# The scan's decay moves to one PSUM buffer, with three work banks and a new item order

**Profile.** One profiled execution on the slowest core, in us unless ns is written; L12 is line 12 of the kernel. 1 busy time (PEld: TensorE's weight loads), 2 busy tenths in 40 slices (PEclk: granted clock), 3 DMA queues, 4 the chain that ended last, 5 costly groups with the idle time before them and its releaser, 6 DMA issues.

```text
span 558.9 us, 5817 instructions
## 1 busy us (share of the span) xinstructions
PE 367.7 (66%) x1654; PEld 240.4 (43%) x1654; DVE 495.3 (89%) x550; ACT 285.2 (51%) x556; POOL 344.8 (62%) x178
## 2 busy tenths in 40 slices
PE   4898924575774566798357656678744889494462
PEld 2474312332241322455235455566621677384332
DVE  3459899999999999999999999995976889988975
ACT  2849783538524836555644443346713746364131
POOL 3000045565846458489967786458794899888673
PEclk9999967687976888989757789689958869798795
DMA  8700201110201111111190465555618477786032
GB/s 234 222 1 1 79 19 38 38 56 20 59 19 38 38 34 38 42 39 38 56 307 21 148 188 162 162 153 175 241 56 262 132 222 244 220 273 209 19 85 61
DMA packets 42095, 62.16 MB, mean 111 GB/s; under 512 B 4688, under 2 KB 26448, under 8 KB 42064
## 3 DMA queue, kind: packets, MB, share of 16 engines
q1 hardware_dynamic: 39648, 56.97, 32.7%
q0 software_dynamic: 2048, 4.20, 2.4%
q10 hardware_dynamic: 368, 0.63, 0.6%
HBM read 52.47 MB, written 9.31 MB: 111 GB/s over the span
## 4 chain that ended last, share of the span: by engine, by line
POOL 23%; DVE 21%; issue 18%; PE 3%; DMA 2%; SPq 1%; POOLq 0%; ACT 0%; DVEq 0%
POOL ring L498 10%; DVE ring L1227 8%; POOL sq L521 4%; POOL uv L521 3%; POOL slot_in L510 3%; POOL ring L383 3%; DVE ring L1214 3%; DMA slot_out<-region 2%; PE p_y L895 1%; DVE u L1179 1%; DVE cmp_a L961 1%; PE work L838 1%; DVE X L1047 1%; DVE cmp_a L1267 1%; DMA uv<-slot_out,pos 0%
## 5 line engine op out<-in xcount | busy, mean ns | idle before, releaser
L498 POOL TENSOR_TENSOR ring<-ring,cs 128x1024 f32<-128x1024 f32 x64 | 191.1, 3001 | 178.8 <-DVE ring L1227 178.7
L1227 DVE TENSOR_TENSOR_SCAN ring<-decay,ring 128x1024 f32<-128x1024 f32 x64 | 185.4, 2920 | 0.4
L895 PE MATMUL p_y<-ring,ident 128*128 128x512 f32 x128 | 75.5, 730 | 39.2 <-POOL ring L383 23.9
L699 ACT ACTIVATE decay<-delta,neg_a 128x511 f32<-128x511 f32 x128 | 84.3, 719 | 14.7 <-DVE ring L1227 12.0
L1214 DVE TENSOR_TENSOR ring<-du,p_b 128x1024 f32<-128x1024 f32 x64 | 76.4, 1210 | 3.4 <-PE p_b L880 2.9
L543 ACT ACT_TABLE_LOAD x40 | 51.3, 1283 | 48.4 <-DVE sq L1297 14.1
L383 POOL TENSOR_TENSOR ring<-ring 128x1024 f32<-128x1024 f32 x24 | 62.0, 2597 | 0.4
L895 PEld LDWEIGHTS p_y<-ring,ident 128*128 128x128 f32 x128 | 28.3, 237 | 73.7 <-POOL ring L383 28.8
L510 POOL DMA_INDIRECT slot_in<-XN,pos x32 | 43.8, 1370 | 15.7 <-issue 8.4
L880 PE MATMUL p_b<-bcs,pick_state 96*128 96x512 bf16 x64 | 27.5, 445 | 32.0 <-DVE ring L1214 32.0
L714 ACT ACTIVATE region<-work,region 128x128 f32<-128x128 f32 x108 | 30.6, 372 | 35.0 <-PE work L929 35.0
(11 more groups left out here) (180 smaller groups left out, 669.2 us busy)
## 6 DMA issues: line engine op xcount, KB each, us to landing
cs<-c_rows SPq DMA_DIRECT2D x64, 256.0 KB, 3.3
region<-experts SPq DMA_DIRECT2D x27, 578.0 KB, 4.8
early<-experts SPq DMA_DIRECT2D x19, 578.0 KB, 4.6
slot_in<-region SPq DMA_DIRECT2D x2, 1472.0 KB, 16.0
region<-slot_in SPq DMA_DIRECT2D x46, 64.0 KB, 3.8
slot_out<-region SPq DMA_DIRECT2D x46, 64.0 KB
X<-x SPq DMA_DIRECT2D x4, 256.0 KB, 9.5
out<-X SPq DMA_DIRECT2D x4, 256.0 KB, 2.3
```

The costliest lines, as they stand in the source:

```text
L498: pool.tensor_tensor(ring[:, g % N_RING], ring[:, g % N_RING], c, ALU.mult)\
L699: ins = act.activation(decay[:, g % N_DA, h, 1:S], delta[:, i % 2, h, 1:S], ACT.Exp, scale=neg_a[:, h, n:n + 1])
L895: ins = pe.matmul(p_y[h][:, :], ident[:, :], ring[:, g % N_RING, h, :], start=(n <= 1 and (i in PAIRED or n == 0)), stop=(n == NS - 1))
L1227: dve.tensor_tensor_scan(flat, decay[:, g % N_DA].rearrange("p h t -> p (h t)"), flat, 0.0, ALU.mult, ALU.add).then_inc(state_ready, 1)
```

**Timings so far.**

- median of 3 runs (lowest to highest): 560.63 us (559.55 to 561.1)
- span of the profiled execution: 558.9 us
- busy: DVE, PE, POOL, ACT: 495.3, 367.7, 344.8, 285.2 us
- first and last start of a scan: 73.6 and 521.0 us
- DVE busy in 75 to 270 us (195 us): 192.4 us, 30 scans started
- DVE busy in 370 to 470 us (100 us): 78.4 us, 13 scans started
- DVE busy in 470 to 528 us (58 us): 54.2 us, 10 scans started, which took 37.45 us

**Reference program.**

```python
dA = jnp.exp(delta[..., None] * A)                 # A = -exp(A_log)
dBu = delta[..., None] * Bm[:, :, None, :] * u[..., None]
def step(h, inp):
    dA_t, dBu_t, C_t = inp
    h = dA_t * h + dBu_t
    y = jnp.einsum('bdn,bn->bd', h, C_t)
    return (h, y)
```

**Modification.**

`decay` was three buffers in SBUF and is now one buffer in PSUM, written by ACT as before. A bank holds 512 floats for each partition, so it takes two banks. They come from `p_b` (one buffer instead of two) and from the work banks (three instead of four). ACT may now write decay g only when scan g-1 is done, where it was g-3; the spread of B for g waits for drive g-1, where it was g-2. The zero columns are set by DVE. Two waits of the second routing are made stricter to fit the new order. The items of `SCHEDULE` stand in a new order; none is added or dropped.

```diff
-stats.0.0 norm.0.0 xt.0.0 stats.0.1 stats.0.2 u0.0.0 norm.0.1 norm.0.2 v0.0.0 base.0 sh_gate.0 u0.0.1 v0.0.1
...
-slot_h.45 slot_y.44 slot_y.45 sum.3.9 sum.3.10 gather.2.0 sum.3.11 sum.3.12 mix.0 mix.1 done.0 sum.3.13 sum.3.14
-gate1.3.1 sum.3.15 done.1 mix.2 scan_out.3 wo1.2 gather.3.0 done.2 wo1.3 mix.3 done.3
+stats.0.0 norm.0.0 xt.0.0 stats.0.1 u0.0.0 v0.0.0 norm.0.1 base.0 u0.0.1 xt.0.1 v0.0.1 sh_gate.0 score.0.0
...
+attn.1.0 xproj.0 dt.0.0 pick.0.0.0 dt.0.1 pick.0.0.1 attn.1.1 count0 softplus.0 wout.1 cast.0.0 sum.0.0 x1.1
+step.0.0 score.2.0 cast.0.1 step.0.1 cast.0.2 step.0.2 cast.0.3 sh_gate.2 stats.1.1 step.0.3 cast.0.4 gate1.0.1
...
+slot_t.45 step.3.14 slot_y.42 cast.3.15 slot_h.44 slot_y.43 step.3.15 slot_h.45 slot_y.44 slot_y.45 sum.3.8
+sum.3.9 sum.3.10 mix.0 mix.1 wo1.2 sum.3.11 sum.3.12 gather.2.0 gather.3.0 sum.3.13 gate1.3.1 sum.3.14 done.0
+sum.3.15 done.1 mix.2 scan_out.3 done.2 mix.3 wo1.3 done.3
...
-BANKS = 4
-N_SET, N_MADE = 15, 7
+BANKS = 3
+N_SET, N_MADE = 14, 7
...
-        N_DA, N_CS, N_RING = 3, 4, 8
-        decay = sb("decay", [P, N_DA, HV, S])
+        N_CS, N_RING = 4, 8
...
-        p_b = [ctx.enter_context(nc.psum_tensor(f"p_b{n}", [P, S], F32)) for n in range(2)]
+        p_b = ctx.enter_context(nc.psum_tensor("p_b", [P, S], F32))
+        decay = ctx.enter_context(nc.psum_tensor("decay", [P, HV, S], F32))
...
                     table(EXP_LN)
                     if n == 0:
                         act.wait_ge(du_ready, i + 1)
-                    if g >= N_DA:
-                        act.wait_ge(state_ready, g - N_DA + 1)
+                    if g >= 1:
+                        act.wait_ge(state_ready, g)
...
-                        ins = act.activation(decay[:, g % N_DA, h, 1:S], delta[:, i % 2, h, 1:S], ACT.Exp,
+                        ins = act.activation(decay[:, h, 1:S], delta[:, i % 2, h, 1:S], ACT.Exp,
                                              scale=neg_a[:, h, n:n + 1])
...
-                    if g >= 2:
-                        pe.wait_ge(drive_ready, g - 1)
-                    pe.matmul(p_b[g % 2][:, :], pick_state[:, n:n + 1].broadcast_to([3 * 2 * NS, P]),
+                    if g >= 1:
+                        pe.wait_ge(drive_ready, g)
+                    pe.matmul(p_b[:, :], pick_state[:, n:n + 1].broadcast_to([3 * 2 * NS, P]),
...
                 elif kind == "count1":
+                    pe.wait_ge(picked_ready, item[1] + 2)
...
+            dve.memset(decay[:, :, 0:1], 0.0).then_inc(zeroed, 1)
...
-                            wait_filled(dve, ("count1", g - 1))
+                            wait_filled(dve, ("rank1", g - 1), ("count1", g - 1))
...
                     dve.tensor_tensor(ring[:, g % N_RING], du[:, i % 2],
-                                      p_b[g % 2][:, :].unsqueeze(1).broadcast_to([P, HV, S]), ALU.mult)\
+                                      p_b[:, :].unsqueeze(1).broadcast_to([P, HV, S]), ALU.mult)\
...
-                    dve.tensor_tensor_scan(flat, decay[:, g % N_DA].rearrange("p h t -> p (h t)"), flat, 0.0,
+                    dve.tensor_tensor_scan(flat, decay[:, :, :].rearrange("p h t -> p (h t)"), flat, 0.0,
                                            ALU.mult, ALU.add).then_inc(state_ready, 1)
```

More of the change, by code:

```diff
@@ L134 @@
-slot_h.45 slot_y.44 slot_y.45 sum.3.9 sum.3.10 gather.2.0 sum.3.11 sum.3.12 mix.0 mix.1 done.0 sum.3.13 sum.3.14
-gate1.3.1 sum.3.15 done.1 mix.2 scan_out.3 wo1.2 gather.3.0 done.2 wo1.3 mix.3 done.3
+stats.0.0 norm.0.0 xt.0.0 stats.0.1 u0.0.0 v0.0.0 norm.0.1 base.0 u0.0.1 xt.0.1 v0.0.1 sh_gate.0 score.0.0
+stats.0.2 sh_up.0 logits.0.0 score.0.1 norm.0.2 score.0.2 score.0.3 stats.0.3 norm.0.3 xt.0.2 attn.0.0 attn.0.1
+xt.0.3 base.1 logits.0.1 wout.0 sh_out.0 logits.0.2 score.1.0 x1.0 logits.0.3 u0.1.0 soft_a.0.0 stats.1.0
@@ new lines @@
+sh_gate.1 v0.1.0 v0.1.1 norm.1.0 xt.1.0 soft_b.0.0 group.0 score.1.1 sh_up.1 group.1 group.2 rank.0.0.0 u1.0.0
+u0.1.1 u1.0.1 rank.0.0.1 sh_out.1 score.1.2 score.1.3 gate1.0.0 rank.0.0.2 rank.0.0.3 u1_sig.0 rank.0.0.4 base.2
+attn.1.0 xproj.0 dt.0.0 pick.0.0.0 dt.0.1 pick.0.0.1 attn.1.1 count0 softplus.0 wout.1 cast.0.0 sum.0.0 x1.1
+step.0.0 score.2.0 cast.0.1 step.0.1 cast.0.2 step.0.2 cast.0.3 sh_gate.2 stats.1.1 step.0.3 cast.0.4 gate1.0.1
+logits.1.0 cast.0.5 score.2.1 sum.0.1 step.0.4 norm.1.1 step.0.5 cast.0.6 step.0.6 xt.1.1 cast.0.7 pair_in
@@ new lines @@
+u1.1.0 logits.1.1 u1.1.1 sum.0.2 u0.2.0 u0.2.1 sum.0.3 step.0.7 cast.0.8 score.2.2 sum.0.4 v0.2.0 sh_up.2
+cast.0.9 sum.0.5 step.0.8 u1_sig.1 cast.0.10 score.2.3 soft_a.1.0 sum.0.6 step.0.9 cast.0.11 sum.0.7 step.0.10
+step.0.11 cast.0.12 v0.2.1 soft_b.1.0 rank.1.0.0 pairs.0 base.3 sum.0.8 rank.1.0.1 xproj.1 step.0.12 attn.2.0
+attn.2.1 cast.0.13 v0.3.0 cast.0.14 dt.1.0 sum.0.9 step.0.13 pairs.1 score.3.0 dt.1.1 step.0.14 wout.2 cast.0.15
+softplus.1 gate1.1.0 sum.0.10 sh_out.2 sum.0.11 sum.0.12 cast.1.0 oct.0 x1.2 step.0.15 rank.1.0.2 score.3.1
@@ new lines @@
+cast.1.1 step.1.0 cast.1.2 cast.1.3 sum.0.13 u0.3.0 step.1.1 rank.1.0.3 u0.3.1 sum.0.14 sum.0.15 step.1.2
+step.1.3 pair_h.0 score.3.2 rank.1.0.4 sum.1.0 v0.3.1 cast.1.4 score.3.3 stats.1.2 oct.1 pick.1.0.0 scan_out.0
+attn.3.0 rank1.0 oct.2 norm.1.2 sum.1.1 sum.1.2 oct.3 count1.0 sum.1.3 gate1.1.1 route1_slots.0.0 step.1.4
+pick.1.0.1 pair_h.1 cast.1.5 wo1.0 scatter.0.0 xt.1.2 step.1.5 route1_slots.0.1 pair_h.2 cast.1.6 pair_h.3
+u1.2.0 scatter.0.1 step.1.6 pair_act.0 gate1.2.0 u1.2.1 gate1.2.1 cast.1.7 step.1.7 sh_gate.3 attn.3.1 sum.1.4
@@ new lines @@
+pair_sum.0 pair_h.4 cast.1.8 logits.1.2 pair_h.5 sum.1.5 step.1.8 u1_sig.2 sum.1.6 cast.1.9 step.1.9 pair_h.6
+cast.1.10 scatter.0.2 pair_h.7 wout.3 xproj.2 sh_up.3 sum.1.7 step.1.10 pair_act.1 cast.1.11 step.1.11
+pair_sum.1 cast.1.12 sh_out.3 x1.3 dt.2.0 dt.2.1 stats.1.3 sum.1.8 cast.1.13 sum.1.9 open.0 scatter.0.3 xt.1.3
+sum.1.10 sum.1.11 sum.1.12 step.1.12 norm.1.3 step.1.13 cast.1.14 logits.1.3 sum.1.13 soft_a.1.1 step.1.14
+soft_b.1.1 softplus.2 cast.1.15 slot_t.0 slot_t.1 slot_t.2 slot_h.0 slot_h.1 slot_t.3 step.1.15 slot_y.0
@@ new lines @@
+cast.2.0 slot_h.2 sum.1.14 slot_y.1 cast.2.1 slot_t.4 sum.1.15 step.2.0 rank.1.1.0 rank.1.1.1 step.2.1 cast.2.2
+slot_y.2 slot_t.5 rank.1.1.2 step.2.2 slot_h.3 slot_t.6 slot_h.4 cast.2.3 slot_y.3 step.2.3 slot_h.5 cast.2.4
+slot_h.6 slot_t.7 slot_y.4 step.2.4 rank.1.1.3 slot_t.8 cast.2.5 slot_h.7 step.2.5 slot_y.5 slot_y.6 slot_h.8
+slot_t.9 cast.2.6 rank.1.1.4 slot_y.7 sum.2.0 slot_t.10 slot_h.9 scan_out.1 slot_t.11 pick.1.1.0 sum.2.1
+step.2.6 cast.2.7 slot_y.8 step.2.7 slot_h.10 cast.2.8 slot_y.9 slot_y.10 slot_h.11 slot_t.12 slot_h.12 step.2.8
@@ new lines @@
+slot_t.13 sum.2.2 pick.1.1.1 wo1.1 cast.2.9 slot_t.14 rank1.1 count1.1 slot_y.11 sum.2.3 slot_h.13 sum.2.4
+sum.2.5 sum.2.6 step.2.9 slot_t.15 slot_h.14 slot_y.12 cast.2.10 slot_y.13 route1_slots.1.0 route1_slots.1.1
+sum.2.7 u1.3.0 slot_t.16 u1.3.1 sum.2.8 sum.2.9 scatter.1.0 slot_t.17 slot_h.15 scatter.1.1 sum.2.10 gate1.3.0
+slot_y.14 scatter.1.2 step.2.10 u1_sig.3 slot_y.15 cast.2.11 slot_t.18 slot_h.16 slot_h.17 step.2.11 cast.2.12
+slot_h.18 slot_y.16 scatter.1.3 slot_y.17 step.2.12 slot_t.19 slot_t.20 cast.2.13 slot_y.18 step.2.13 xproj.3
@@ new lines @@
+slot_t.21 slot_h.19 slot_t.22 slot_h.20 slot_y.19 cast.2.14 open.1 step.2.14 slot_h.21 slot_y.20 slot_y.21
+dt.3.0 cast.2.15 slot_h.22 dt.3.1 slot_y.22 sum.2.11 sum.2.12 sum.2.13 step.2.15 gather.0.0 softplus.3 slot_t.23
+slot_t.24 cast.3.0 slot_h.23 slot_h.24 slot_t.25 step.3.0 slot_y.23 cast.3.1 slot_t.26 slot_h.25 slot_y.24
+step.3.1 slot_t.27 cast.3.2 slot_y.25 step.3.2 sum.2.14 slot_h.26 slot_h.27 slot_t.28 cast.3.3 slot_t.29
+slot_y.26 cast.3.4 slot_y.27 slot_h.28 slot_h.29 sum.2.15 step.3.3 sum.3.0 slot_t.30 step.3.4 cast.3.5 slot_y.28
@@ new lines @@
+scan_out.2 slot_y.29 slot_h.30 slot_t.31 slot_h.31 sum.3.1 step.3.5 cast.3.6 slot_y.30 slot_t.32 slot_t.33
+step.3.6 slot_h.32 slot_y.31 cast.3.7 slot_h.33 slot_t.34 slot_y.32 slot_h.34 sum.3.2 slot_t.35 sum.3.3 step.3.7
+slot_y.33 gather.1.0 cast.3.8 slot_y.34 slot_t.36 step.3.8 slot_h.35 slot_h.36 slot_t.37 cast.3.9 slot_y.35
+slot_h.37 slot_t.38 sum.3.4 sum.3.5 step.3.9 cast.3.10 slot_y.36 sum.3.6 slot_t.39 step.3.10 slot_t.40 slot_h.38
+slot_y.37 cast.3.11 slot_h.39 slot_y.38 slot_t.41 slot_h.40 slot_t.42 step.3.11 cast.3.12 slot_y.39 slot_h.41
@@ L136 @@
+sum.3.7 slot_t.43 step.3.12 cast.3.13 slot_y.40 slot_h.42 step.3.13 cast.3.14 slot_t.44 slot_y.41 slot_h.43
+slot_t.45 step.3.14 slot_y.42 cast.3.15 slot_h.44 slot_y.43 step.3.15 slot_h.45 slot_y.44 slot_y.45 sum.3.8
+sum.3.9 sum.3.10 mix.0 mix.1 wo1.2 sum.3.11 sum.3.12 gather.2.0 gather.3.0 sum.3.13 gate1.3.1 sum.3.14 done.0
+sum.3.15 done.1 mix.2 scan_out.3 done.2 mix.3 wo1.3 done.3
 """
@@ L305, in build @@
         slots_zeroed = sem("slots_zeroed")
-        a_ready, a_negated = sem("a_ready"), sem("a_negated")
+        a_ready, a_negated, zeroed = sem("a_ready"), sem("a_negated"), sem("zeroed")
         filled = sem("filled")
```

(9 more changed lines are left out.)

**After the run.** The kernel now needs 9.6% less time.

| | before | after |
|---|---|---|
| median | 560.87 us | 506.12 us |
| ratio, 95% interval | | 0.9043 (0.901 to 0.9077) |
| span of the profiled execution | 558.9 us | 502.8 us |
| first start of a scan to last start | 447.4 us (73.6 to 521.0) | 391.4 us (73.3 to 464.7) |
| last start of a scan to the end | 37.9 us | 38.1 us |

The change is 54.7 us faster, four times what was predicted, and outside the range. The start and the tail are unchanged: all of it comes from the part in which scans run. In what follows, a median is that of all executions, while a ratio leaves out those over 1.5% longer than the fastest of the same kernel; only the two kernels with POOL's work left out had such executions, so these two are compared by their ratios.

The account below looks back on a forecast made before the run. The prediction took DVE to bound the kernel while scans run, idling only at the expert slots. From 560.6 us it took 30 gained and added 17 of costs: 547.6, predicted as 548 us, range 527 to 566.

Parts of the forecast that it names:

- That the scan waits for POOL, that PSUM ends it, and that 41 us leave DVE's scan time: Scans with two SBUF operands take turns with POOL's C product; with the decay in PSUM, 41 us leave DVE.
- That as much waiting leaves POOL: At POOL's products, which take turns with scans: as much waiting goes as the 41 us off DVE.
- That only 30 of the 41 us reach the end: Gain at the end: 15 us from ten scans between 470 and 528 us, 10 around 320 to 420, 5 elsewhere.
- What was to be removed, sized from the kernel before: Scan waits on DVE, from mean and median before: 64 x (2.920 - 2.283) = 41 us.
- That the one buffer costs 13 us and `p_b` and the third bank 4 more: Decay handovers left uncovered by the drive, 0.4 us in half the steps: 13 us; ACT delays and scarcer buffers: 4.
- The way to the other side, by decays that come late, at 42 us: ACT reaches most decays late; half the scans wait 1.3 us more, 42 us, time about 575; slower given 0.23.

**Why the prediction was wrong in size and right in direction.**

The cause of the outcome is the place of the decay. With everything else as in the kernel after and the decay buffer alone moved back to SBUF, the kernel took 559.47 us instead of 506.12; the kernel before, timed beside it, took 559.91. A scan that reads both operands from SBUF takes turns with POOL's multiplications and additions; one that reads its decay from PSUM does not. With POOL's work reduced to two columns for each instruction, the scans took at most 2.293 us with the decay in SBUF as well, and the place was worth 2.5 us instead of 53.4, with overlapping intervals. And each of the 49 scans over 2.6 us, in the traces of the kernel before and of the one with the buffer moved back, ended 2.15 to 2.16 us after a product or addition on POOL did.

The Trainium skill states the same rule in "SBUF — State Buffer", section "Who interferes with whom": a DVE instruction with two SBUF inputs contends with a GpSimd instruction that reads SBUF, and one with at most one SBUF input does not, outside the two-port modes. These traces agree: the drive, with one operand in PSUM, never took over 1.223 us, and the scan's longest fell from 8.482 us to 2.292.

Point by point:

- *That the scan waits for POOL, that PSUM ends it, and that 41 us leave DVE's scan time*: right. The scans went from 185.4 to 146.2 us, 39.2 less, with the median unchanged.
- *That as much waiting leaves POOL*: wrong, though the profile after seems to say it. POOL's C products went from 191.1 to 152.6 us, but the new order alone, with the decay in SBUF, brought them to 161.4. With the order fixed, moving the one buffer to PSUM took 7.1 us off them (159.7 to 152.6).
- *That only 30 of the 41 us reach the end*: wrong, and the first step that failed. With the order held fixed, the scans lost 49.7 us and the time 53.4; in the old order 28.1 and 31.2. The prediction counted 15 us for the scans between 470 and 528 us, 10 around 320 to 420 and 5 elsewhere. The trace of the kernel before has waits of 16.0 us there (in 9 scans; the tenth that it counted had begun before 470), 12.1 and 12.5. So what was discounted lay mostly elsewhere, 7.9 us of it between 75 and 270 us, where the prediction itself called DVE the bound (192.4 of 195 us busy). The waits that the sum took for absorbed by DVE's slack came back too: at the expert slots, with the new order and the decay in SBUF, one scan alone waited 9.5 us.
- *Why the end moved by slightly more than the scans' own waits* is open. By the spans of the two profiled executions with the new order, 55.9 us (558.7 - 502.8), 49.7 are scans, 2.7 DVE's other instructions and 3.5 its idle time; in the old order the spans differ by 28.8 us (593.4 - 564.6), the scans by 28.1. The granted TensorE clock was also higher with the decay in PSUM (0.869 against 0.833 of full speed, new order), and what that gave was not measured.
- *What was to be removed, sized from the kernel before*: 41 us was the old order's figure. With the new order in place, scans in SBUF wait 49.7 us (one buffer) to about 54 (three buffers: 200.0 - 64 x 2.283). The growth is in the first part of the kernel: scans that start before 320 us waited 9.9 us before and 21.9 with the new order and one buffer in SBUF. The sum priced the place within an order that the change replaces.
- *That the one buffer costs 13 us and `p_b` and the third bank 4 more*: wrong, the second step that failed. With all buffers in SBUF and the new order, the kernel took 558.02 us with the many buffers and 559.47 with the few: 1.5 us, within the uncertainty, not 17. In the kernel after, DVE waited for a decay 6.6 us in all, ten times. Behind a scan ACT took 1.30 us and the drive covered 1.20 of it, as computed (0.26 us left in a step, not 0.4), and at the other 54 of the 64 scans the trace puts no wait down to the decay.
- *The way to the other side, by decays that come late, at 42 us*: a loss of nearly that size exists in the old order, but not by that way. With the few buffers in the old order (39 of 64 casts moved behind the scan before them) the kernel took 598.12 us with the decay in SBUF, 38 us above before, and 566.96 with it in PSUM. In the latter DVE waited for a decay only 10.4 us, 19 times; its waits for expert results were 31.9 us (12.6 before) and for `p_b` 20.6 (2.9 before). That 38 is near 42 is chance.
- *The new order*, which the sum left out: alone it changed the time to 558.02 from 559.91 us, within the uncertainty of no change (0.995 to 1.0005). It did take 32.4 us off DVE's other instructions, but the scans grew by 14.6 us and DVE's idle time by 14.7. Its worth is that it can live with few buffers. The parts of the change do not add up: the order alone is worth about -2 us, the place and the few buffers in the old order with the moved casts +7, and all together -54.

So the sum should have read: 560 us, less 2 for the order, plus 1.5 for the scarcer buffers, less 53.4 for the place, about 506. That it meets the 506.12 measured is no test, since the three terms are differences between runs that start at the kernel before (559.91) and end at the kernel after. What part of the old order's 38 us falls to each buffer is open.

**What to carry to other kernels.**

When a DVE instruction's mean is well above its median and its minimum equals its median, its busy time holds waits; see whether POOL is running two-operand work at those moments. If one operand is made by ACT or PE, it can be put into PSUM. Here, in a kernel that DVE bounds, the whole of the waited time came back in both orders (53.4 us for 49.7 of scan waits, 31.2 for 28.1). Price such a change against the schedule that it comes with: fewer buffers cost 1.5 us in a list arranged for them and 38, with the moved casts, in one that was not. And compare busy times only with the order held fixed: the order alone took 32.4 us off DVE's other instructions and 29.7 off POOL's products, and the kernel was not clearly faster.

**What the runs showed that I had not expected.**

- A DVE instruction that waits for POOL is not let in between POOL's instructions: it waited 9.5 us for five of them run back to back, and was recorded as one scan of 11.76 us. Nor did starting first help: a scan that started at 263.71 us during an indirect transfer waited for the addition that POOL started at 264.27.
- POOL's indirect transfers did not stretch a scan, but were stretched by it. With POOL's products left out and nothing else changed, the transfers that started during a scan took 1.83 to 2.88 us with both scan operands in SBUF and 0.94 to 0.98 with one in PSUM (1229 against 1028 ns on average over all 32 of the largest group).
- ACT wrote the decay slightly faster to PSUM than to SBUF: 686 against 717 ns for 511 elements, 2.0 us in all, and off DVE's path but for the 0.03 us a step that is seen in the timelines (0.26 against 0.29).
